# Rotary embedding without the swap of halves: two heads' halves as separate tiles, rotated by VectorE alone

**Profiler page.** How to read it: one execution, slowest core, us unless ns; L and a number is a source line. 1 busy time by engine, 2 the same in 40 slices (tenths; PEclk the granted TensorE clock), 3 DMA queues, 4 the chain that set the end, 5 groups by cost and what they waited for, 6 DMA issues and landing times.

```text
span 139.8 us, 2210 instructions; the slowest of 8 cores (136.9 to 139.8 us)
## 1 busy us (share of the span) xinstructions
PE 112.9 (81%) x728; PEld 101.3 (72%) x728; DVE 111.7 (80%) x239; ACT 74.2 (53%) x177; POOL 78.0 (56%) x83
## 2 busy tenths in 40 slices
PE   6929999989948997977839996988256969799970
PEld 6917679978928997966828896978254848788960
DVE  0101589999999999999999997769996799847572
ACT  3103698677977495874951869663051343134600
POOL 0002438969999999998896277559202960100011
PEclk9995998899998699999997799999999999999999
DMA  3699827999999104119950000000000000000002
GB/s 109 94 346 358 313 92 209 301 339 275 255 245 379 46 0 111 76 20 248 351 167 6 0 0 0 5 2 0 0 0 0 0 2 5 0 0 0 5 0 75
DMA packets 8411, 15.50 MB, mean 111 GB/s; under 512 B 592, under 2 KB 4816, under 8 KB 8400
## 3 DMA queue, kind: packets, MB, share of 16 engines
q1 hardware_dynamic: 8400, 15.36, 36.0%
HBM read 15.09 MB, written 0.26 MB: 110 GB/s over the span
## 4 chain that ended last, share of the span: by engine, by line
DVE 48%; PE 32%; issue 7%; DMA 6%; POOL 2%; ACT 2%; SPq 1%; POOLq 0%; DVEq 0%; ACTq 0%
DVE rot L936 8%; DMA wk_raw<-in_w_k 6%; PE bank L360 6%; DVE toe L965 6%; DVE u L1032 5%; DVE z L1012 5%; PE bank L396 4%; DVE prob L946 3%; DVE rot L928 3%; PE bank L386 3%; DVE gu_hi L912 2%; PE bank L518 2%; DVE oT_lo L956 2%; PE bank L420 2%; PE bank L519 2%
## 5 line engine op out<-in xcount | busy, mean ns | idle before, releaser
L1235 POOL TENSOR_TENSOR swp<-swp,consts 128x512 f32<-128x512 f32 x16 | 23.5, 1480 | 17.3 <-ACT swp L721 17.3
L928 DVE TENSOR_TENSOR rot<-bank,consts 128x512 f32<-128x512 f32 x16 | 10.8, 679 | 10.1 <-ACT swp L721 10.1
L936 DVE TENSOR_TENSOR rot<-rot,swp 128x512 f32<-128x512 f32 x16 | 17.9, 1140 | 0.1
L720 ACT COPY swp<-bank 64x512 f32<-64x512 f32 x16 | 9.3, 584 | 15.1 <-PE bank L360 9.2
L1250 POOL TENSOR_TENSOR kv<-ctxT 128x128 f32<-128x128 f32 (+7 forms) x32 | 16.2, 539 | 0.0
L1240 POOL TENSOR_TENSOR prob<-prob,rinv 128x512 f32<-128x512 f32 x8 | 10.0, 1252 | 9.7 <-DVE rinv L952 9.7
L734 ACT ACTIVATE prob<-prob,nmax 128x128 f32<-128x128 f32 x32 | 12.5, 394 | 2.8 <-DVE nmax L946 2.8
L420 PE MATMUL bank<-probT,v 128*128 128x128 f32 x64 | 9.4, 293 | 3.9 <-DVE oT_lo L956 3.2
L965 DVE SCALAR_TENSOR_TENSOR toe<-consts,toe 128x128 f32<-128x128 f32 x16 | 12.2, 812 | 0.0
L1258 POOL TENSOR_TENSOR rstd_x<-var_x,half_neg 128x1 f32<-128x1 f32 x4 | 2.2, 552 | 17.5 <-DVE var_x L985 17.5
L396 PE MATMUL bank<-rot 128*128 128x128 f32 x64 | 8.9, 282 | 3.5 <-DVE rot L936 2.4
(11 more groups left out here) (133 smaller groups left out, 344.5 us busy)
## 6 DMA issues: line engine op xcount, KB each, us to landing
wv_raw<-in_w_v SPq DMA_DIRECT2D x4, 512.0 KB, 10.6
wo_raw<-in_w_o SPq DMA_DIRECT2D x4, 512.0 KB, 10.5
gu_raw<-in_gu SPq DMA_DIRECT2D x4, 512.0 KB, 10.1
wq_raw<-in_w_q SPq DMA_DIRECT2D x3, 512.0 KB, 7.7
wk_raw<-in_w_k SPq DMA_DIRECT2D x3, 512.0 KB, 5.7
toe<-in_toe SPq DMA_DIRECT2D x2, 640.0 KB, 7.1
toe<-in_toe SPq DMA_DIRECT2D x2, 384.0 KB, 10.9
down_raw<-in_down SPq DMA_DIRECT2D x1, 640.0 KB, 6.4
```

The source lines that it names most:

```text
L928: nc.vector.tensor_tensor(to, view(ps_qk[n % 2], 2 * LOCAL, SEQ), cos.unsqueeze(1).to_broadcast([P, 2 * LOCAL, SEQ]), ALU.mult).then_inc(s ...
L936: nc.vector.tensor_tensor(to, to, swp[n % 2], ALU.add).then_inc(rotated, 1)
L1235: nc.gpsimd.tensor_tensor(s, s, sin.unsqueeze(1).to_broadcast([P, 2 * LOCAL, SEQ]), ALU.mult).then_inc(sin_set, 1)
```

**Timings so far.**

| | before |
|---|---|
| time, median of 3 runs | 141.97 us (141.33 to 142.78) |
| the profiled execution's own time | 141.7 us |
| its span on the slowest core | 139.8 us |
| TensorE matmul / weight load busy | 112.9 / 101.3 us |
| VectorE busy | 111.7 us |
| ScalarE busy | 74.2 us |
| GpSimd busy | 78.0 us |
| the chain that ended last | VectorE 48%, TensorE 32%, issue 7%, DMA 6% |

**Reference program.**

```python
def _rope(x):                      # D = 128, tables by position
    even, odd = jnp.split(x, 2, axis=-1)
    return jnp.concatenate([even * cos - odd * sin, even * sin + odd * cos], axis=-1)
...
q = _rope(jnp.einsum('btm,hmd->bthd', x, w_aq))      # 16 heads of 128
k = _rope(jnp.einsum('btm,hmd->bthd', x, w_ak))
v = jnp.einsum('btm,hmd->bthd', x, w_av)
s = jnp.einsum('bihd,bjhd->bhij', q, k) / D_HEAD - INF_APPROX * mask
o = jnp.einsum('bhij,bjhd->bihd', jax.nn.softmax(s, axis=-1), v)
r = jnp.einsum('bihd,hdm->bim', o, w_ao)
...
x = _layernorm(x + attention(x))
x = _layernorm(x + xattn(ctx, ctx, x, ssm_kernel, D))   # causal convolution of products, times x
x = _layernorm(x + ffn(x))                              # 8 experts, top 2, and a shared one
```

**Change tried.** The weights of q and k are laid out by pairs of heads: one projection is q alone or k alone of two heads, with the first halves of both heads in the first 256 columns of the bank and the second halves in the other 256. Both halves of a head now lie on the same partitions. VectorE does the rotation in three steps: bank times sines into SBUF (cross), bank times cosines in place (scale), and the add with the halves exchanged (rotate). The swap on ScalarE and the sine product on GpSimd are gone. A head's scores are two accumulated products of 64 rows, and the scores use two banks, so convolution and mixing share a third. The splits of weights are dealt out anew, and the order of every engine changes, also in the last part of the kernel.

```diff
+    ident, mask, cos = (consts[:, i * P:(i + 1) * P] for i in (0, 1, 4))
+    sines = consts[:, 2 * P:4 * P].rearrange("p (h t) -> p h t", h=2)
+    iota, skip = consts[:, 5 * P:5 * P + EXPERTS], consts[:, 5 * P + EXPERTS:]
...
-            part[n, i] = keep.split(f"w{n}{i}", [P, HEADS_AT_ONCE, BLK, HEAD_DIM])
+            part[n, i] = keep.split(f"w{n}{i}", [P, HEAD_PAIRS, 2, BLK, P])
...
-    swp = [keep(f"swp{i}", [P, WIDE]) for i in range(2)]
+    crossed = [keep(f"crossed{i}", [P, 2, LOCAL * SEQ]) for i in range(2)]
...
-    ps_s, ps_o = bank[5], bank[6]
-    ps_y = bank[7]
+    ps_s = [bank[5], bank[7]]
+    ps_o = ps_y = bank[6]
...
-    def rotated_of(i, t, j):
+    def rotated_of(i, t, j, half):
 
         hg, b = UNITS[i]
-        return rot[:, (hg % RING) * HEADS_AT_ONCE + j, "qk".index(t), b]
+        slot = (hg % RING) * 2 * HEAD_PAIRS + 2 * (j // 2) + "qk".index(t)
+        return rot[j % 2 * HALF:(j % 2 + 1) * HALF, slot, half, b]
...
+            sp.dma_start(consts, consts_d).then_inc(consts_in, 16)
             load("q0b")
             load("k0b")
-            sp.dma_start(consts, consts_d).then_inc(consts_in, 16)
             load("v0")
-            load("q0c")
-            load("k0c")
...
-                hg, j = divmod(n, HEADS_AT_ONCE)
+                hg, r = divmod(n, 2 * HEAD_PAIRS)
+                pair, t = r // 2, "qk"[r % 2]
                 if n >= 2:
 
-                    pe.wait_ge(scaled, n - 1)
+                    pe.wait_ge(rotated, n - 1)
                 x_hi, x_lo, x = (w.rearrange("p k b t -> p k (b t)") for w in (xT_hi, xT_lo, xT_raw))
-                for a, t in enumerate("qk"):
-                    name = f"{t}{hg}"
-                    to = ps_qk[n % 2][:, a * LOCAL * SEQ:(a + 1) * LOCAL * SEQ]
-                    hi, lo, whole = (w[:, j] for w in part[t, hg % W_BUFS])
-                    if hg == 0:
-                        pe.wait_ge(raw_in[name + "abcc"[j]], 16)
-                        if n == 0:
-                            pe.wait_ge(xT_in, 16)
-                        for k in range(BLK):
+                if hg == 0:
+                    pe.wait_ge(raw_in[t + "0" + "ab"[pair]], 16)
+                    if n == 0:
+                        pe.wait_ge(xT_in, 16)
+                else:
+                    pe.wait_ge(lo_set[f"{t}{hg}"], 1)
+                    if n == 2 * HEAD_PAIRS:
+                        pe.wait_ge(xT_lo_set, 1)
+                for half in range(2):
+                    to = ps_qk[n % 2][:, half * LOCAL * SEQ:(half + 1) * LOCAL * SEQ]
+                    hi, lo, whole = (w[:, pair, half] for w in part[t, hg % W_BUFS])
+                    for k in range(BLK):
+                        if hg == 0:
                             mm = nc.tensor.matmul(to, whole[:, k], x[:, k], start=k == 0, stop=k == BLK - 1)
-                        continue
-                    pe.wait_ge(hi_set[name], 1)
-                    if n == HEADS_AT_ONCE:
-                        pe.wait_ge(xT_lo_set, 1)
-                    for k in range(BLK):
-                        nc.tensor.matmul(to, hi[:, k], x_hi[:, k], start=k == 0, stop=False)
-                    pe.wait_ge(lo_set[name], 1)
-                    for k in range(BLK):
-                        nc.tensor.matmul(to, lo[:, k], x_hi[:, k], start=False, stop=False)
-                    for k in range(BLK):
-                        mm = nc.tensor.matmul(to, hi[:, k], x_lo[:, k], start=False, stop=k == BLK - 1)
+                        else:
+                            nc.tensor.matmul(to, hi[:, k], x_hi[:, k], start=k == 0, stop=False)
+                            nc.tensor.matmul(to, lo[:, k], x_hi[:, k], start=False, stop=False)
+                            mm = nc.tensor.matmul(to, hi[:, k], x_lo[:, k], start=False, stop=k == BLK - 1)
                 mm.then_inc(qk_projected, 1)
...
             def scores(i):
-                pe.wait_ge(rotated, HEADS_AT_ONCE * (UNITS[i][0] + 1))
+                pe.wait_ge(rotated, 2 * HEAD_PAIRS * (UNITS[i][0] + 1))
                 if i >= 1:
 
                     pe.wait_ge(masked, i)
-                for j in range(HEADS_AT_ONCE):
-                    to = ps_s[:, j * P:(j + 1) * P]
-                    mm = nc.tensor.matmul(to, rotated_of(i, "q", j), rotated_of(i, "k", j), start=True, stop=True)
+                for pair in range(HEAD_PAIRS):
+                    for half in range(2):
+                        for a in range(2):
+                            to = ps_s[a][:, pair * P:(pair + 1) * P]
+                            q, k = (rotated_of(i, t, 2 * pair + a, half) for t in "qk")
+                            mm = nc.tensor.matmul(to, q, k, start=half == 0, stop=half == 1)
                 mm.then_inc(scored, 1)
...
-            def mix(i):
+            def mix(i, convolved_before):
 
                 hg, b = UNITS[i]
                 pe.wait_ge(p_copied, i + 1)
+                if convolved_before:
+                    pe.wait_ge(y_copied, convolved_before)
...
-            def convolve(s):
+            def convolve(s, mixed_before):
 
                 groups = CONV[s]
+                if mixed_before:
+                    pe.wait_ge(o_lo, mixed_before)
...
             wake()
             project_qk(0)
             project_qk(1)
-            project_v(0, 0)
             project_qk(2)
             project_qk(3)
+            project_v(0, 0)
+            scores(0)
+            project_qk(4)
             project_v(0, 1)
-            project_qk(4)
             project_qk(5)
-            scores(0)
-            put_x(1)
+            scores(1)
             project_qk(6)
-            convolve(0)
+            turn_probs(0, values_before=2)
             project_qk(7)
-            turn_probs(0, values_before=2)
-            scores(1)
-            mix(0)
...
-            def swap(n):
-
-                act.wait_ge(qk_projected, n + 1)
-                if n >= 2:
-
-                    act.wait_ge(rotated, n - 1)
-                nc.scalar.copy(swp[n % 2][0:HALF], ps_qk[n % 2][HALF:P])
-                nc.scalar.copy(swp[n % 2][HALF:P], ps_qk[n % 2][0:HALF]).then_inc(swapped, 1)
...
-            def scale(n):
+            def cross(n):
 
                 if n == 0:
                     dve.wait_ge(consts_in, 16)
-                dve.wait_ge(swapped, n + 1)
-                if n >= RING * HEADS_AT_ONCE:
+                dve.wait_ge(qk_projected, n + 1)
+                at = ps_qk[n % 2].rearrange("p (h b t) -> p h b t", h=2, b=LOCAL)
+                to = crossed[n % 2].rearrange("p h (b t) -> p h b t", b=LOCAL)
+                nc.vector.tensor_tensor(to, at, sines.unsqueeze(2).to_broadcast([P, 2, LOCAL, SEQ]), ALU.mult).then_inc(cross_set, 1)
+
+            def scale(n):
+
+                dve.wait_ge(cross_set, n + 1)
+                at = view(ps_qk[n % 2], 2 * LOCAL, SEQ)
+                nc.vector.tensor_tensor(at, at, cos.unsqueeze(1).to_broadcast([P, 2 * LOCAL, SEQ]), ALU.mult).then_inc(scaled, 1)
+
+            def rotate(n):
+
+                dve.wait_ge(scaled, n + 1)
+                if n >= RING * 2 * HEAD_PAIRS:
 
                     dve.wait_ge(scored, LOCAL)
-                to = rot[:, n % (RING * HEADS_AT_ONCE)].rearrange("p a b t -> p (a b) t")
-                nc.vector.tensor_tensor(to, view(ps_qk[n % 2], 2 * LOCAL, SEQ), cos.unsqueeze(1).to_broadcast([P, 2 * LOCAL, SEQ]),
-                                        ALU.mult).then_inc(scaled, 1)
-
-            def rotate(n):
-
-                dve.wait_ge(scaled, n + 1)
-                dve.wait_ge(sin_set, n + 1)
-                to = rot[:, n % (RING * HEADS_AT_ONCE)].rearrange("p a b t -> p (a b t)")
-                nc.vector.tensor_tensor(to, to, swp[n % 2], ALU.add).then_inc(rotated, 1)
+                to = rot[:, n % (RING * 2 * HEAD_PAIRS)].rearrange("p h b t -> p h (b t)")
+                at = ps_qk[n % 2].rearrange("p (h c) -> p h c", h=2)
+                nc.vector.tensor_tensor(to, at, crossed[n % 2][:, ::-1], ALU.add).then_inc(rotated, 1)
...
             set_zeros()
             set_xT_lo()
+            cross(0)
             scale(0)
+            rotate(0)
+            cross(1)
             scale(1)
-            rotate(0)
             rotate(1)
-            set_lo("q1")
+            cross(2)
             scale(2)
-            set_lo("k1")
+            rotate(2)
+            cross(3)
             scale(3)
-            rotate(2)
             rotate(3)
+            mask_max(0)
+            cross(4)
+            scale(4)
+            rotate(4)
+            invert(0)
             add_skip(CONV[0])
-            scale(4)
-            mask_max(0)
+            cross(5)
             scale(5)
-            rotate(4)
-            set_hi("k2")
-            invert(0)
-            set_lo("v1")
             rotate(5)
+            cross(6)
+            mask_max(1)
             scale(6)
-            set_lo("q2")
-            mask_max(1)
+            cross(7)
+            rotate(6)
             scale(7)
-            rotate(6)
```

(280 more changed lines are left out.)

55 lines of the change are left out of this document (22 added, 33 removed).

**Forecast.** The prediction took VectorE to bound the kernel where the change acts: 10 us less splitting against 4 us more rotation, some 6 us net, shrunk by TensorE's costs to 4 or 5, so 142.0 - 4.5 = 137.5 us, range 133 to 142.5.

**After the run.** Faster: a run takes 8.0% less time than it did.

| | before | after |
|---|---|---|
| time, median | 142.38 us (141.33 to 143.91) | 130.78 us (130.2 to 131.04) |
| ratio to before | | 0.920, interval 0.911 to 0.929 |
| VectorE busy in the profiled execution | 111.7 us | 94.8 us |
| TensorE matmul busy | 112.9 us | 113.2 us |
| ScalarE, GpSimd busy | 74.2, 78.0 us | 57.4, 58.3 us |

A forecast was written before the change was run, and what follows sets the result against it.

The forecast's parts named there:

- Splits given away: Splitting of weights on VectorE: twelve lower and six upper parts become seven and four, 24.6 to about 14.5 us, 10 less.
- VectorE bounds the kernel where the change acts: From 20 to 70 us VectorE is busy 49.5 of 50 us, and the chain of waits runs mostly over its work.
- Rotation costs VectorE 4 us more, and a step that reads PSUM takes 679 ns: VectorE's rotary work: 29 us before; after, 16 x 3 steps reading PSUM at 679 ns make 32.6 us.
- VectorE's net gain is 6 us: VectorE's work: 10 us less splitting against 4 us more rotation, some 6 us less, shrinking to 4 or 5 through TensorE.
- TensorE pays up to 9 us for the scores, if the halves don't overlap: Scores on TensorE: twice the products, 64 rows each; the old fill 9 us, the extra cost is nothing to 9 us.
- pairs on different rows and banks: Scores on TensorE: 64-row products paired this way may overlap, so that the doubled products cost nothing.
- TensorE has 6.3 us free from 20 to 70 us: TensorE's free time in that stretch, 6.3 us, absorbs most of what the doubled score products may cost.
- At the end only the order changes: At the end of the kernel little changes but the order; no size was given.

**Why the prediction had the direction right and the size wrong.**

The main cause of the 11.6 us: VectorE set the pace of the attention part, and its busy time fell by 16.9 us (111.7 to 94.8), where 6 were forecast. Splits given away made 11.7 us, and the longer rotation took 4.5 back; that much was forecast, within 2 us. Another 10.5 us lie in instructions that the change doesn't rewrite (skip additions 7.5, upper products 3.0). They had been busy without working, held up by GpSimd.

Putting only the last rotary add back on SBUF operands, with all orders as in the kernel after, brought VectorE to 110.1 us and the ratio to before from 0.920 to 0.972: 7.4 of the 11.4 us that the ratio gives as the gain. Putting seven splits back on VectorE cost 5.6 us. The two overlap, so they can't be added up.

- *VectorE bounds the kernel where the change acts.* Right. In the variants of the kernel after that keep its orders or change only the splits, the time rose with VectorE's busy time, though not at one rate (in the second row only one core was busier, and the ratio is that of the kernel after):

| kernel | VectorE busy on the slowest core (all cores), us | time, us | ratio to before |
|---|---|---|---|
| after | 94.8 (94.7 to 96.1) | 130.8 | 0.920 |
| after, other order of the 64-row products | 99.6 (the other seven 95.1 to 96.1) | 132.3 | 0.918 |
| after, eight more GpSimd additions | 100.7 (100.4 to 105.4) | 133.8 | 0.942 |
| after, splits back on VectorE | 103.0 (103.0 to 104.0) | 136.4 | 0.963 |
| after, rotary add on SBUF operands | 110.1 (104.0 to 110.2) | 139.9 | 0.972 |
| the same, eight more GpSimd additions | 113.6 (110.6 to 114.0) | 147.0 | 1.035 |

- *Rotation costs VectorE 4 us more, and a step that reads PSUM takes 679 ns.* Right: 33.2 us against 28.7, 690 to 698 ns each.
- *VectorE's net gain is 6 us.* This is the step that failed. The sum took the mean times of the kernel before for the splits that stay on VectorE, and put the gain in all its other instructions at nothing. But those means held the hold-up by GpSimd: the rotary add of 1140 ns had a shortest time of 656, the skip addition of 812 ns one of 342. The untouched skip additions alone gave 7.5 us, and the untouched upper products 3.0. Taking away GpSimd's 23.5 us of sine products is only part of the reason. In the new rotation under the old orders, where they are gone too, the skip additions took 7.3 us (before 12.2, after 4.7) and the upper products still 8.0. So 4.9 of the 10.5 us came with the rotation, and the other 5.6 only when splits and orders were dealt anew; for the upper products, a GpSimd split then ran behind them and not beside them. The shortest beside the mean duration would have shown what there was to gain. The 1140 against 679 ns for two steps of equal size was taken for the price of the operation.
- The Trainium skill, page "SBUF — State Buffer", section "Who interferes with whom", states that a VectorE instruction with two SBUF inputs contends with a GpSimd instruction that reads SBUF. It calls the shared pair of ports an exclusive lock, has the order of issue decide who blocks, and states that a VectorE instruction with at most one SBUF input does not contend (outside the two-port modes). The traces agree: a skip addition begun 0.10 us after a GpSimd split lasted 2.41 us and ended 0.15 us after it, while none of the 16 rotary adds with an operand in PSUM exceeded 0.69 us.
- *TensorE pays up to 9 us for the scores, if the halves don't overlap.* The upper bound was far off: the doubled products fill 9.7 us against 8.9. The reason supposed, pairs on different rows and banks, is worth little: with the two halves of a head one right behind the other, on the same rows and bank, a unit's scores took 1.19 us against 1.09, and the ratio to before was 0.918 against 0.920. Whether they overlap all the same stays open.
- *TensorE has 6.3 us free from 20 to 70 us.* Right, and all of it was used: TensorE went from 43.7 to 50.0 us busy of 50 there, and it makes up 48% of the chain that ended last, VectorE 18% (before 32% and 48%).
- *At the end only the order changes.* From the first row's sum of products on, right: that part took 39.4 us before and 39.3 after. But the order counted just ahead of it. With a GpSimd split no longer beside them, the first row's upper products took 1.9 us of the chain that ended last, before 4.5.
- *What the prediction left out.* The change depends on the new orders. The new rotation under the orders and splits of before took 158.9 us, 16.4 more than the kernel before beside it, with VectorE and TensorE busy 68% and 76%. Moving the splits of seven lower parts back to VectorE in the new orders cost 5.6 us. So the re-dealing isn't a side matter: without it the change is a loss. How the 16.4 us divide between the bank that the projections hold longer, the bank that mixing shares with convolution, and the order of the loads and copies wasn't tried.

**What to carry to other kernels.**

When VectorE and GpSimd both work on SBUF, compare the shortest with the mean duration of the same instruction. Here a mean of twice the shortest was a wait that counted as busy time, and it went away when one operand moved to PSUM or when the orders put GpSimd's work elsewhere. Count such a gain over all of the engine's instructions, not only over those that the change rewrites. A change that alters when buffers come free needs its engine orders dealt anew before it is judged: here the same rotation gave 158.9 us in the old orders and splits and 130.8 in its own.

**What the runs showed of the hardware.**

- A VectorE instruction of 0.34 us took up to 2.4 us beside a GpSimd split of SBUF data; the hold-up works the other way too, as a GpSimd split that began under a held-up VectorE add took 2.84 us in place of 2.36.
- Eight GpSimd additions put into its idle time cost 3.0 us when the rotation's add had an operand in PSUM and 7.1 us (by the ratios 9) when both were in SBUF.
- A 64-row float32 product shows the same two records as one of 128 rows, but sixteen records filled 1.09 us where eight of the 128-row kind filled 0.91: 68 ns against 114 apiece. With the two halves of a head one right behind the other the sixteen filled 1.19 us, 74 ns apiece.
